# First call, first layer: the second layer's raw weights and rotary tables loaded behind the last partner swap

## The diff under test

The raw weights of the second layer are no longer the first thing that SyncE issues in the first layer; they are issued behind its last swap. The tables of the second layer are not loaded in the layer norm but behind those raw weights. Of the four high pieces, the first moves on ScalarE from behind the first pair's exponentials to between the two halves of the last pair's; the first low piece moves on DVE from behind the third pair's bias to just ahead of the first half's residual.

```diff
@@ FirstLayer
     def load(self, sp):
+        self.load_tables(sp, 0)
+
+    def load_tables(self, sp, layer):
         pr = self.pr
-        for layer in range(2):
-            sp.dma_start(pr.rot[:, layer, :, :].rearrange("p c t -> p (c t)"), pr.tables).then_inc(pr.tables_in[layer], 16)
+        sp.dma_start(pr.rot[:, layer, :, :].rearrange("p c t -> p (c t)"), pr.tables).then_inc(pr.tables_in[layer], 16)
@@ layer_phase, sync
-                if split is not None:
-                    split.load_next(sp)
                 def swap(p, isk):
...
                 fill(3)
                 swap(3, 0)
+                if split is not None:
+                    split.load_next(sp)
+                    split.load_tables(sp, 1)
@@ layer_phase, scalar
                 probs(0, 0)
                 probs(0, 1)
-                next_high(0)
                 square(3, 1)
...
                 probs(3, 0)
+                next_high(0)
                 probs(3, 1)
                 copy_turned(3, 0)
                 next_high(1)
@@ layer_phase, vector
                 row_max(2)
                 bias(2)
-                next_low(0)
                 copy_turned(1, 0)
...
                 copy_o(3)
+                next_low(0)
                 residual(0)
                 shift_lower(0)
                 next_low(1)
```

## What the kernel has to compute

```python
def _layer(x, wqkv, qs, ksc, wo, lg, lb, w1, b1, w2, b2):
    h = shift_token(x)
    q, k, v = jnp.split(h @ wqkv, 3, axis=-1)     # 8 heads of 64
    q, k = l2norm(q) * qs, l2norm(k) * ksc
    q, k = rotary_xpos(q, k)      # q * cos * scale + rotate_half(q) * sin * scale
    x = x + local_attention(q, k, v) @ wo         # windows of 64, own and previous
    h = layernorm(shift_token(x)) * lg + lb
    a, g = jnp.split(h @ w1 + b1, 2, axis=-1)
    return x + (a * gelu(g)) @ w2 + b2

for l in range(DEPTH):                            # DEPTH = 2
    x = _layer(x, wqkv[l], ...)
...
x = x + 0.5 * _L1_ffn_ref(_layernorm(x), ...)     # first call
x = x + _L1_attn_ref(_layernorm(x), ...)          # recurrence
x = x + 0.5 * _L1_ffn_ref(_layernorm(x), ...)     # second call
```

## The kernel as it stood

| what | value |
|---|---|
| time, median of 3 | 645.89 us |
| the profiled execution: its time, span of its slowest core | 647.28 us, 645.5 us |
| spans of the 8 cores | 639.6 to 645.5 us |
| first layer, first call: DVE's first instruction | 388.37 us |
| second layer, first call: DVE's first instruction | 451.80 us |
| issue of both layers' tables; of the raw weights | 383.90; 392.79 us |
| issue of the last swap, first layer; second layer | 421.70; 480.82 us |
| swaps of both layers, from issue to landing, min / median / max | 1.9 / 2.0 / 7.7 us |
| raw weights of the second layer, from issue to landing | 8.4 us |
| DMA busy share, 388.3 to 410.3 us; 451.7 to 471.0 us | 0.65; 0.28 |
| granted PE clock in the same stretches | 0.77; 0.91 |
| the low piece that moves, on DVE at 426.12 us | 0.82 us |
| DVE idle ahead of the first half's residual, at 437.64 us | 0.79 us |

### Its profile

How to read it: one execution, slowest core, us unless ns; L and a number is a source line. 1 busy time by engine, 2 the same in 40 slices (tenths; PEclk the granted TensorE clock), 3 DMA queues, 4 the chain that set the end, 5 groups by cost and what they waited for, 6 DMA issues and landing times. The chain is left out here.

```text
span 645.5 us, 10017 instructions; the slowest of 8 cores (639.6 to 645.5 us)
## 1 busy us (share of the span) xinstructions
PE 584.6 (91%) x3176; PEld 373.1 (58%) x3176; DVE 502.9 (78%) x804; ACT 430.6 (67%) x1047; POOL 374.1 (58%) x347
## 2 busy tenths in 40 slices
PE   8899999999899989979999997799879979898897
PEld 4667778533333333457777864467557635665575
DVE  2899888689995999579888877687786447866874
ACT  4658877587627865276678854597486656775775
POOL 1679999269943898056999953621550215405513
PEclk9999999999999999999999998789899999899989
DMA  8960000100000000010000007300230003201300
GB/s 207 286 212 1 1 2 0 46 0 1 1 0 0 2 0 0 21 64 1 2 2 1 1 19 254 105 26 2 81 108 3 21 1 115 75 2 57 115 19 18
DMA packets 11525, 30.13 MB, mean 47 GB/s; under 512 B 2512, under 2 KB 3024, under 8 KB 10064
## 3 DMA queue, kind: packets, MB, share of 16 engines
q1 hardware_dynamic: 11328, 29.42, 14.9%
q10 hardware_dynamic: 144, 0.07, 0.0%
HBM read 17.15 MB, written 0.26 MB: 27 GB/s over the span
## 5 line engine op out<-in xcount | busy, mean ns | idle before, releaser
L664 POOL TENSOR_TENSOR hlm<-hm,hhm 128x512 fp32r<-128x512 f32 x88 | 120.5, 1372 | 9.1 <-ACT hhm L573 8.4
L463 PE MATMUL banks<-xhm,wghm 128*128 128x512 f32 x184 | 75.0, 408 | 6.9 <-DVE gum L317 3.5
L562 ACT ACTIVATE sgm<-banks 128x512 f32<-128x512 f32 x92 | 54.8, 596 | 39.5 <-PE banks L467 39.0
L1160 POOL TENSOR_TENSOR dBu_mamba<-dtu_mamba,Bs_mamba 128x1024 f32<-128x1024 f32 x30 | 70.2, 2355 | 6.3 <-ACT Bs_mamba L997 3.2
L467 PE MATMUL banks<-xlm,wghm 128*128 128x512 f32 x184 | 73.7, 401 | 0.0
L464 PE MATMUL banks<-xhm,wglm 128*128 128x512 f32 x184 | 73.1, 397 | 0.0
L1204 DVE TENSOR_TENSOR_SCAN hs_mamba<-banks,dBu_mamba 128x1024 f32<-128x1024 f32 x32 | 72.2, 2278 | 0.2
L317 DVE TENSOR_TENSOR gum<-banks,sgm 128x512 f32<-128x512 f32 x88 | 60.2, 686 | 15.0 <-ACT sgm L562 14.1
L325 DVE TENSOR_TENSOR hm<-banks,gum 128x512 f32<-128x512 f32 x88 | 59.3, 681 | 6.9 <-POOL hlm L664 5.3
L902 PE MATMUL banks<-ffn_raw,ident 128*128 128x512 f32 x128 | 62.9, 617 | 1.0 <-DVE ffn_raw L1218 1.0
L573 ACT ACTIVATE hhm<-hm 128x512 fp32r<-128x512 f32 x88 | 55.1, 626 | 12.7 <-DVE hm L325 12.3
(11 more groups left out here) (271 smaller groups left out, 1449.9 us busy)
## 6 DMA issues: line engine op xcount, KB each, us to landing
rot_cf<-rot_bf SPq DMA_DIRECT2D x64, 128.0 KB, 2.0
expert_raw<-in_experts SPq DMA_DIRECT2D x7, 1152.0 KB, 15.4
Vf<-Vf SPq DMA_DIRECT2D x28, 128.0 KB, 2.3
ffn_raw<-in_ffn SPq DMA_DIRECT2D x2, 1301.0 KB, 7.5
rot<-in_consts SPq DMA_DIRECT2D x2, 1024.0 KB, 8.0
mamba_w<-in_mamba SPq DMA_DIRECT2D x2, 696.0 KB, 14.7
ffn_vec<-in_ffn SPq DMA_DIRECT2D x2, 389.5 KB, 24.0
expert_raw<-in_experts SPq DMA_DIRECT2D x2, 192.0 KB, 4.5
```

What stands on the lines that cost most here:

```text
L463: pe.matmul(ps[:, bank, :], lhsT=wgh[:, s, at:at + P], rhs=xh[:, :], start=True, stop=False)
L562: act.activation(sg[:, q % 2, :], ps[:, 2 + q % 2, :], ACT.Silu).then_inc(silu.sem, 1)
L664: pool.tensor_tensor(hl[:, j % RING, :], h[:, j % HRING, :], hh[:, j % RING, :].bitcast(F32), ALU.subtract).then_inc(low.sem, 1)
L1160: pool.tensor_tensor(dBu[:, slot, :, :], dtu[:, :, :], Bs[:, slot, :].unsqueeze(1).to_broadcast([P, HALF, T]), ALU.mult).then_inc(driven.s ...
```

## Measured

Run time went down by 0.57%.

The changed kernel takes 642.31 us (median of 6 runs, 640.94 to 643.02) against 645.88 us before (6 runs, 645.22 to 646.61): 3.57 us less, a ratio of 0.9943 with a 95% interval of 0.993 to 0.9956. In some executions one die shows a lower mean clock than the other and takes some per cent longer; the ratios leave these out. The profiled execution's slowest core is core 1, with a span of 640.4 us; the cores take 635.8 to 640.4 us.

The account below looks back on a forecast made before the run. The prediction took the first layer as one serial stretch between its neighbours, so its savings shorten the run. Its terms, -3.9 - 0.3 + 0.6 = -3.6 us, gave 642.4 us, range 640.9 to 644.6 us.

Parts of the forecast that it names:

- The main cause: First layer: GpSimd idles 9.25 us until the first swap of partners lands, against 4.75 us in the second layer.
- Queued behind the raw weights and the tables: First layer: the first swap was claimed to stand in the queue behind both large loads, GpSimd idle 9.25 us.
- The second layer as a price: Second layer as nearly exact twin: 57.9 us against the first layer's 61.8 us to the last operation's start, 3.9 us saved.
- The first layer's tables, 0.3 us: First layer: its tables, no longer sharing with the second layer's, land somewhat earlier, worth perhaps 0.3 us.
- The cost of the moved high piece: ScalarE: 0.78 us piece ahead of the last exponentials, 0.21 us idle at the copy behind; 0.6 us counted.
- The low piece: DVE, first layer: the moved piece, 0.82 us, falls into a gap of 0.79 us and costs nothing.
- The landing: Raw weights, issued at about 418 us, land near 427 us, before the high piece wants them at about 429 us.
- the feared stall of the last exponentials: Raw weights land several microseconds late, ScalarE waits ahead of the last exponentials, tail gives back about 4.5 us: 647.0 us.

## Review

### Why the prediction was right, and where its terms were off

**The main cause, as forecast: the 1.3 MB load of raw weights was in flight at the first swap of partners.** With the whole change, that load behind the last swap, the wait of GpSimd for the first swap fell from 9.25 to 3.77 us on the slowest cores, and the time from 645.88 to 642.31 us. With the raw weights and the two pieces moved and the tables left, the ratio to the kernel before was 0.9948 (0.9931 to 0.9965), against 0.9943 for the whole change. The tables moved alone gave 1.0007 (0.9985 to 1.0029), the pieces alone 1.0002 (0.9983 to 1.0022). Leaving a quarter of the raw weights ahead of the swaps and everything else old gave 0.9942 (0.992 to 0.9964).

**"Queued behind the raw weights and the tables": the tables did not matter, and the queue is not SyncE's.** The tables moved alone changed nothing (1.0007, above). With the raw weights issued on ScalarE's queue, 0.03 us after the second half of the first swap had been issued on SyncE's, the ratio was 1.001 (0.9987 to 1.0032) and that half still took 9.4 us to land, where swaps with no large load beside them took 1.9 to 3.4 us. It is not the order within one issuing queue but the DMA engines that both queues share: for 5 us they moved 90 packets of the weights and none of the swap.

The Trainium skill, "DMA: Bandwidth & Descriptors", section "Issuing engines are not separate DMA queues", says that DMAs started by different engines run on the same 16 DMA engines and interleave. The trace agrees that they share them, 9.4 us for the half swap beside 9.1 us for the load; the interleaving was coarse, with the 5 us just named. The same page of the Trainium skill, section "Queues, rings and completion order", has each DMA engine take turns between queues by whole packets, typically of 9 to 17 descriptors. The load has 144 packets in the profile's count, 9 for each of 16 engines; if the profile counts descriptors by that name, that is one whole packet each and fits the gap of 5 us. No run here follows a single engine, so this stays an inference.

**The second layer as a price: the right size, by two effects that hid each other.** The forecast took 3.9 us as the difference between the first layer (61.8 us) and the second (57.9 us) before the change. The changed first layer takes 58.8 us on the slowest core, and 56.0 to 56.5 us on six others. The second layer was no clean price, since its own DVE start to first row maximum was 16.2 us there, and is 14.9 us on seven cores of the changed kernel. The wait itself fell by 5.48 us, more than the 4.5 us between the two layers' waits before; then, on core 1, TensorE ran from 400 to 406 us at a granted clock of 0.50, and the first row maximum came 17.67 us after the layer's start. Of the 5.56 us gained at the first rotation that core kept 2.97 us. Its match is core 5, which has the first rotation equally late, at 8.08 us, and the first row maximum at 15.19 us: the clock cost core 1 2.5 us. What TensorE did before does not tell the two apart. In the four stretches of 3 us from the layer's start it was busy for 2.02, 2.46, 1.85 and 2.96 us on core 1 and for 2.02, 2.47, 1.85 and 2.96 us on core 5; the granted clock was 1.00, 1.00, 1.00 and 0.89 against 1.00 throughout, and then 0.50 against 1.00. Why one fell and not the other stays open. With eight idle products added ahead of the first scores no core lost clock in that stretch in one profile, but the ratio of 0.9922 (0.9901 to 0.9942) cannot be told from 0.9943 (0.993 to 0.9956) without them. The time is that of the slowest of eight cores, and one core at the lower clock is enough: in each of the six executions of the changed kernel the slowest core had a mean clock of 0.976 to 0.984 and took 639.2 to 641.2 us, while cores at 0.987 or 0.989 took 635.7 to 637.6 us.

**Outside the forecast: the second layer got shorter too.** Nothing in it was changed, yet in the two profiles its start to its last operations took 57.87 us before and 56.25 us after on the slowest cores. Two cores of eight had its first row maximum at 14.9 us before, seven after, the others at 15.9 to 17.5 us. A second profile of each kernel could differ, so whether the change did this is not shown. But the 3.57 us of the time cannot be put down to the first layer alone. By the same two profiles that layer gave 2.9 us on the slowest cores and 5.0 us on the median core.

**The first layer's tables, 0.3 us: at most 0.1 us found.** They did land earlier, and DVE's 0.83 us wait for them is gone. But on core 1 DVE's scaling of two tables then took 3.05 us where it had taken 2.23 us, and the first swap was issued 5.35 us from the layer's start instead of 5.43 us.

**The cost of the moved high piece, forecast at 0.6 us: about 0.2 us.** Between the slowest cores nothing shows: from the first row maximum to the last operations 41.15 us against 41.12 us. The two pieces moved alone gave 1.0002 (0.9983 to 1.0022), which leaves room for 0.6 us (0.1%). Cores with the full clock and the first row maximum at 14.9 us tell more. With a quarter of the raw weights ahead and both pieces in their old places, the last operations stand at 55.67 to 55.71 us from the layer's start (three cores). With the raw weights behind the swaps, both pieces moved and the tables left, they stand at 55.86 to 55.93 us (three cores). On one core of each, ScalarE's copy for the last pair starts at 40.45 us after a wait of 0.21 us in the first kernel, and at 40.77 us without a wait in the second, so there it is held up by ScalarE. The forecast charged 0.78 us less the 0.21 us of idle time to the tail; but the piece also left its old place on ScalarE, and the end is later by only 0.2 us. The whole change stands at 56.01 to 56.33 us on three such cores, another 0.1 to 0.5 us, for which no run shows a cause. The low piece cost next to nothing, as forecast: the first half's residual starts 0.95 us after the moved piece does, 0.83 us of it the piece's own time.

**The landing, as forecast.** The raw weights were expected near 427 us and wanted at 429 us; they landed at 426.7 us and the high piece ran at 429.35 us without a wait. So the feared stall of the last exponentials did not come.

The sum of -3.9 - 0.3 + 0.6 = -3.6 us met the measured -3.57 us. The direction and the cause were understood; the closeness is luck. The small terms of 0.3 and 0.6 us were mostly not there and have opposite signs, and the large one stands for a gain of 5.0 us on the median core and a loss of 2.5 us by the clock on the slowest.

### What to carry to other kernels

A large load issued just before a small transfer on the critical chain can cost it the load's own time in flight, whichever queue issues it (9.4 beside 9.1 us here): place it behind the last such transfer, or cut it so that only what is needed early goes ahead (325 KB ahead of the swaps kept the whole gain here). A twin stage in the same trace is a good price for removing a wait, but read its granted clock, and on several cores, before its duration is taken as clean. With the slowest of eight cores as the metric, compare cores with and without the lower clock before a stage's gain is read from one of them.

### What the runs showed that was not expected

One half of a swap, issued 0.03 us before the large load and on another queue, took 9.4 us to land, where swaps with no large load beside them take 1.9 to 3.4 us; for 5 us of it the DMA engines moved the load alone. And the same program, in one execution, was granted the full clock from 394 to 412 us on five cores (0 and 4 to 7) and half of it from 400 to 406 us on core 1, which cost that core 2.5 us at the first row maximum against core 5, whose TensorE had done the same work at the same times up to 10 us from the layer's start.
